# Attention and ternary FFN layer: V made for all groups from a stationary x and kept in memory, output tiles spread over two banks, rounding on ScalarE, FFN written out

## The edit

V is made in group 0 alone, for all four groups at once: a tile has 128 rows of x stationary and the weights of all groups moving, so that it comes out with the rows on the partitions and needs no transpose. Its 16 tiles are split into hi and lo on a stage of two, stored to memory (`v_aside`), and 128 columns of it are fetched for each group and batch. V tiles and output tiles take turns on two banks, in one order laid down for all 64 slots. The V weights lie where half of the residual comes later. The turned probabilities have one buffer where they had two. ScalarE rounds the weights and x where GpSimd did; GpSimd takes the rest. The hardware loops of the FFN and their branches are written out, here for one engine.

```diff
-        resid = sb("resid", [P, B * QT, D])
+        resid = sb("resid", [P, 2 * QT, D])
+        with nc.sbuf_tensor("wv_hi", [P, KT, G * P], F32R) as wv_hi, nc.sbuf_tensor("wv_lo", [P, KT, G * P], F32R) as wv_lo:
+            pass
+        resid_late = sb("resid_late", [P, 2 * QT, D])
...
-        vt = sb("vt", [P, S])
-        v_hi = sb("v_hi", [P, S], F32R)
-        v_lo = sb("v_lo", [P, S], F32R)
+        vals = sb("vals", [P, 2, 2, S], F32R)
+        stage = sb("stage", [P, 2, 2, S], F32R)
         probs = sb("probs", [P, PW])
-        turned = sb("turned", [P, 2, PW])
+        turned = sb("turned", [P, PW])
...
-        K_BANK, V_BANK, Q_BANK, CTX_BANK, OUT_BANK = 3, 4, 5, 6, 7
+        K_BANK, Q_BANK, CTX_BANK = 3, 5, 6
+        TURN_BANKS = (7, 4)
...
+        x1_slots = {12: 0, 13: 1, 14: 2, 15: 3}
+        stats_slots = {7: (0, (0, 1)), 9: (0, (2, 3)), 15: (1, (0, 1))}
+        aggregate_slots = {9: 0}
+        norm_slots = {10: (0, (0, 1)), 11: (0, (2, 3))}
+        tern_slots = {14: (0, 1), 15: (2, 3)}
+
+        amid = {s: [] for s in range(G * N)}
+        behind = {s: [] for s in range(G * N)}
+        for b, t, s, at in ((0, 1, 0, behind), (0, 2, 0, behind), (0, 3, 0, behind), (1, 0, 2, amid), (1, 1, 2, behind),
+                            (1, 2, 3, amid), (1, 3, 3, behind), (2, 0, 4, amid), (2, 1, 4, behind), (2, 2, 5, amid),
+                            (2, 3, 6, behind), (3, 0, 8, behind), (3, 1, 9, amid), (3, 2, 10, behind),
+                            (3, 3, 12, behind)):
+            at[s].append(("v", b, t))
+        for k in range(G * B - 1):
+            s = k * HPG + HPG + 2
+            amid[s].append(("out", k, 0))
+            amid[s + 1].append(("out", k, 1))
+            behind[s + 1].append(("out", k, 2))
+            (amid[s + 2] if k < G * B - 2 else behind[s + 1]).append(("out", k, 3))
+
+        soon = {s: amid[s] + behind[s][:-1] for s in range(G * N)}
+        late = {s: behind[s - 1][-1:] if s else [("v", 0, 0)] for s in range(G * N + 1)}
+        in_turn = [("v", 0, 0)] + [p for s in range(G * N) for p in amid[s] + behind[s]]
+        turn_of = {p: r for r, p in enumerate(in_turn)}
+        N_TURNS = len(in_turn)
...
+        v_aside = nc.dram_tensor("v_aside", (B, P, 2, QT, S), F32).ap()
...
+            def keep_v(p):
+
+                kind, b, t = p
+                if kind == "v":
+                    sp.wait_ge(turn_freed, START + turn_of[p] + 1)
+                    sp.dma_start(v_aside[b][:, :, t, :], stage[:, (b * QT + t) % 2, :, :].bitcast(F32)).then_inc(v_sent[b][t], 16)
+
+            def fetch_v(k):
+
+                g, b = divmod(k, B)
+                if g == 0:
+                    for t in range(QT):
+                        sp.wait_ge(v_sent[b][t], 16)
+                if k >= 2:
+                    sp.wait_ge(ctx_ready, START + (k - 1) * HPG)
+                sp.dma_start(vals[:, k % 2, :, :].rearrange("p l (t c) -> p (l t) c", t=QT).bitcast(F32),
+                             v_aside[b].rearrange("p l t c -> p (l t) c")[:, :, g * P:(g + 1) * P]).then_inc(
+                                 v_landed[k % 2], 16)
...
-                sp.dma_start(aside[par], turned[:, par, :]).then_inc(turn_sent[par], 16)
+                sp.dma_start(aside[par], turned[:]).then_inc(turn_sent[par], 16)
+                for p in amid[head]:
+                    keep_v(p)
...
-            loads = {1: (0, 1), 2: (2, 3), 3: (4,), 6: (5,), 7: (6,), 8: (7,), 9: (8,), 11: (9,)}
-            tern_loads = {12: (3, 4), 15: (5, 6)}
-            resid_loads = {1: 0, 2: 1, 5: 2, 9: 3}
+            loads = {1: (0, 1), 2: (2, 3), 6: (4,), 7: (5,), 8: (6,), 9: (7,), 11: (8,)}
+            tern_loads = {14: (3, 4), 15: (5, 6)}
+            resid_loads = {5: 0, 9: 1, 13: 2, 14: 3}
+            fetches = {0: 1, 1: HPG, 2: 2 * HPG, 3: 3 * HPG + 1} | {k: k * HPG - 2 for k in range(B, G * B)}
+            fetch_at = {s: k for k, s in fetches.items()}
...
-            def round_to(dst, src):
-
-                wide = ones[:, 0:P].unsqueeze(1).to_broadcast([P, 4, P])
-                return nc.gpsimd.tensor_tensor(dst.rearrange("p (a b) -> p a b", b=P),
-                                               src.rearrange("p (a b) -> p a b", b=P), wide, ALU.mult)
...
-                wait_apart()
-                round_to(hi, raw[:, s, :]).then_inc(w_hi_done, 1)
                 pool.wait_ge(w_hi_done, n_hi)
-                nc.gpsimd.tensor_tensor(lo, raw[:, s, :], hi.bitcast(F32), ALU.subtract).then_inc(w_split, 1)
+                nc.gpsimd.tensor_tensor(lo, staged(piece) if phase == "first" else raw_of(order_of(piece, phase, g)),
+                                        hi.bitcast(F32), ALU.subtract).then_inc(w_split, 1)
...
+            def weight_high(piece, g):
+                i = order_of(piece, "loop", g)
+                raw_wait(act, i)
+                copy(parts(piece)[0], raw_of(i)).then_inc(w_hi_done, 1)
...
+            def v_high(p):
+
+                kind, b, t = p
+                if kind == "v":
+                    j = b * QT + t
+                    act.wait_ge(turn_ready, turn_of[p] + 1)
+                    if j >= 2:
+                        act.wait_ge(v_sent[(j - 2) // QT][(j - 2) % QT], 16)
+                    copy(stage[:, j % 2, 0, :], turn_bank(p)).then_inc(v_hi_done, 1)
...
+            def free_bank(p):
+
+                kind, k, t = p
+                if kind == "out":
+                    dve.wait_ge(turn_ready, turn_of[p] + 1)
+                    done = add_out(k % B, t, turn_bank(p))
+                else:
+                    dve.wait_ge(v_hi_done, k * QT + t + 1)
+                    at = stage[:, (k * QT + t) % 2, :, :]
+                    done = low(at[:, 1, :], turn_bank(p), at[:, 0, :])
+                done.then_inc(turn_freed, 1)
...
-                    if n >= 2:
-                        dve.wait_ge(turn_sent[par], 16 * (g * (N // 2) + n // 2))
-                    else:
-                        dve.wait_ge(turn_sent[par], 16 * (g * (N // 2)))
...
+                    if head:
+                        dve.wait_ge(turn_sent[1 - par], 16 * ((head - 1) // 2 + 1))
...
+            def v_tile(to, b, t):
+                at = slice(b * S + t * P, b * S + (t + 1) * P)
+                return product(to, [
+                    t for k in range(KT) for t in (
+                        (xt_hi[:, k, at], wv_hi[:, k, :]), (xt_lo[:, k, at], wv_hi[:, k, :]),
+                        (xt_hi[:, k, at], wv_lo[:, k, :]))])
+
+            def take_turn(p):
+
+                kind, k, t = p
+                r = turn_of[p]
+                if r >= 2:
+                    pe.wait_ge(turn_freed, START + r - 1)
+                if kind == "v":
+                    if t == 0:
+                        x_of(k)
+                    done = v_tile(turn_bank(p), k, t)
+                else:
+                    if t == 0:
+                        pe.wait_ge(ctx_split, START + (k + 1) * HPG)
+                        if k % B == 0:
+                            pe.wait_ge(wd_split, (k // B + 1) * HPG)
+                    done = out_tile(turn_bank(p), k % B, t)
+                done.then_inc(turn_ready, 1)
...
+            take_turn(("v", 0, 0))
...
+                    for p in amid[g * N + n]:
+                        take_turn(p)
+
+                    if n >= 2 or g > 0:
+                        pv(g * N + n - 2, n % 2)
...
-                        pe.wait_ge(vt_copied, g * B + b + 1)
-                        for t in range(QT):
-                            last = nc.tensor.transpose(ps[:, V_BANK, t * P:(t + 1) * P],
-                                                       vt[:, t * P:(t + 1) * P], ident[:])
-                        last.then_inc(v_ready, 1)
...
+                    for p in behind[g * N + n]:
+                        take_turn(p)
...
-            with pe.Fori(0, C) as c:
+            for c in range(C):
```

More of the change, by code:

```diff
@@ L196, in layer @@
         fraw_landed = [sem(f"fraw_landed{i}") for i in range(FRAW)]
+        wv_landed = [sem(f"wv_landed{k}") for k in range(KT)]
+        v_sent = [[sem(f"v_sent{b}{t}") for t in range(QT)] for b in range(B)]
+        v_landed = [sem(f"v_landed{p}") for p in range(2)]
         x_landed = [[sem(f"x_landed{b}{k}") for k in range(KT)] for b in range(B)]
@@ L274, in layer @@
         stored = sem("stored")
-        first = [("k", 0, 0), ("q", 0, 0), ("v", 0, 0), ("q", 0, 1), ("q", 0, 2), ("q", 0, 3)]
+        first = [("k", 0, 0)] + [("q", 0, h) for h in range(HPG)]
         x_pieces = [("x", b, k) for b in range(B) for k in range(KT)]
+        v_pieces = [("v", 0, k) for k in range(KT)]
         current = [("d", 0, h) for h in range(HPG)]
-        ahead = [("k", 1, 0), ("q", 1, 0), ("v", 1, 0), ("q", 1, 1), ("q", 1, 2), ("q", 1, 3)]
+        ahead = [("k", 1, 0)] + [("q", 1, h) for h in range(HPG)]
@@ L283, in layer @@
         PER_G = len(current) + len(ahead)
-        assert PER_G % RAW == 0
         N_FIRST = len(first)
```

(163 more changed lines are left out.)

231 lines of the change are left out of this document (92 added, 139 removed).

## The program it belongs to

```python
# x (4, 512, 512) f32; 16 heads in 4 groups (4 heads share one K and V), head size 128
q  = einsum('bsh,he->bse', x, w_q).reshape(b, sq, 4, 4, 128)
kv = einsum('bsh,he->bse', x, w_kv); k, v = split(kv, 2, axis=-1)   # 4 groups x 128 each
scores = where(causal, einsum('bqgpd,bkgd->bgqpk', q, k) * 128 ** -0.5, -inf)
ctx = einsum('bgqpk,bkgd->bqgpd', softmax(scores), v)
x = layernorm(x + einsum('bse,eh->bsh', ctx, w_dense))
wu, wg, wd = (clip(round(w / s), -1, 1) * s with s = mean(|w|) + 1e-8, for each weight)   # 2048 wide
x = layernorm(x + einsum('bse,de->bsd', silu(x @ wu.T) * (x @ wg.T), wd))
```

## Where the time went without the edit

| | |
|---|---|
| median of 3 runs | 1088.3 us |
| profiled execution, and its span | 1087.92 us, 1086.0 us |
| PE busy (weight loads) | 1053.4 us, 97% (891.1 us, 82%) |
| DVE busy | 760.5 us, 70% |
| ACT busy | 449.0 us, 41% |
| POOL busy | 416.7 us, 38% |
| DMA | 132.95 MB, mean 122 GB/s |
| share of the chain that ended last | PE 87%, DVE 6%, DMA 2%, ACT 2%, issue 2%, POOL 1% |

### Its profile

The page is one execution under the profiler, slowest core; times in us unless marked ns, Lnnn a source line. Parts: engine busy times, 40 slices in busy tenths (PEclk is TensorE's granted clock), DMA queues, the critical chain, the costliest instruction groups (busy, mean ns, idle before and its releaser), DMA issues.

```text
span 1086.0 us, 15832 instructions
## 1 busy us (share of the span) xinstructions
PE 1053.4 (97%) x5078; PEld 891.1 (82%) x5078; DVE 760.5 (70%) x2125; ACT 449.0 (41%) x1066; POOL 416.7 (38%) x304
## 2 busy tenths in 40 slices
PE   7799999999999999999999998989999999999997
PEld 6588888888888888888888887868887888788885
DVE  6888777777777777777778888775664355445656
ACT  4555554554555555545544444332322222222220
POOL 6685355363355344345436324450242022213101
PEclk9899999999999999999999999999999999999999
DMA  7866654555644555554453343411021011011022
GB/s 252 248 199 193 218 165 141 181 168 158 177 151 146 166 175 175 170 160 151 130 177 116 122 121 117 148 57 40 1 78 39 0 48 48 19 35 42 10 77 77
DMA packets 72306, 132.95 MB, mean 122 GB/s; under 512 B 7728, under 2 KB 40496, under 8 KB 72240
## 3 DMA queue, kind: packets, MB, share of 16 engines
q1 hardware_dynamic: 65328, 119.57, 35.6%
q10 hardware_dynamic: 6912, 12.59, 3.9%
HBM read 85.98 MB, written 46.14 MB: 122 GB/s over the span
## 4 chain that ended last, share of the span: by engine, by line
PE 87%; DVE 6%; DMA 2%; ACT 2%; issue 2%; POOL 1%; SPq 0%; POOLq 0%; DVEq 0%; ACTq 0%
PE ps L1107 65%; PE ps L1333 10%; PE ps L1142 10%; DVE probs L870 1%; POOL raw L525 1%; ACT probs L651 1%; DMA fraw<-in_w_down 1%; PE ps L1215 1%; DVE turned L881 1%; PE ps L1281 1%; DVE stats L764 0%; PE ps L1185 0%; DVE resid L785 0%; DVE probs L917 0%; DMA resid<-in_x_t 0%
## 5 line engine op out<-in xcount | busy, mean ns | idle before, releaser
L501 POOL TENSOR_TENSOR pt_lo<-pt_lo,pt_hi 128x512 fp32r<-128x512 f32 (+1 forms) x128 | 199.8, 1582 | 356.5 <-ACT pt_hi L604 356.5
L651 ACT ACTIVATE probs<-probs,negmax 128x128 f32<-128x128 f32 (+3 forms) x256 | 140.9, 552 | 233.7 <-DVE negmax L922 233.7
L525 POOL TENSOR_SCALAR raw<-fraw,nthr 128x512 f32<-128x512 f32 x48 | 79.1, 1657 | 208.1 <-DMA fraw<-in_w_gate 133.3
L1107 PE MATMUL ps<-xt_hi,wa_lo 128*128 128x512 f32 x384 | 150.2, 391 | 0.0
L1107 PE MATMUL ps<-xt_lo,wa_hi 128*128 128x512 f32 x384 | 150.1, 391 | 0.0
L1107 PE MATMUL ps<-xt_hi,wa_hi 128*128 128x512 f32 x384 | 149.9, 390 | 0.0
L881 DVE STREAM_TRANSPOSE turned<-probs 128x256 f32<-128x256 f32 (+1 forms) x384 | 136.0, 380 | 2.2
L917 DVE CUSTOM_DVE_ANT_0 probs<-ps,mask 128x256 f32<-128x256 f32 (+2 forms) x192 | 105.0, 552 | 3.7 <-PE ps L1107 1.0
L870 DVE TENSOR_SCALAR probs<-probs,rinv 128x128 f32<-128x128 f32 (+3 forms) x256 | 107.2, 440 | 0.0
L1107 PE MATMUL ps<-wd_hi,mid_hi 128*128 128x512 f32 x256 | 102.1, 399 | 0.8 <-DVE resid L761 0.8
L1107 PE MATMUL ps<-kt,qt_hi 128*128 128x256 f32 (+2 forms) x384 | 102.1, 355 | 0.0
(11 more groups left out here) (134 smaller groups left out, 2326.8 us busy)
## 6 DMA issues: line engine op xcount, KB each, us to landing
aside<-turned SPq DMA_DIRECT2D x64, 640.0 KB, 3.0
pt_lo<-aside SPq DMA_DIRECT2D x256, 160.0 KB, 3.1
resid<-in_x_t SPq DMA_DIRECT2D x16, 256.0 KB, 6.0
raw<-in_w_q SPq DMA_DIRECT2D x16, 256.0 KB, 4.5
fraw<-in_w_up ACTq DMA_DIRECT2D x16, 256.0 KB, 4.4
raw<-in_w_dense SPq DMA_DIRECT2D x16, 256.0 KB, 4.3
resid<-in_x SPq DMA_DIRECT2D x4, 1024.0 KB, 7.8
fraw<-in_w_gate ACTq DMA_DIRECT2D x16, 256.0 KB, 2.7
```

What stands on the lines that cost most here:

```text
L501: nc.gpsimd.tensor_tensor(to, to.bitcast(F32), in_quarters(pt_hi[:, :], lo, hi).bitcast(F32), ALU.subtract).then_inc(pt_split, 1)
L525: nc.gpsimd.tensor_scalar(below[m % len(below)], fraw[:, m % FRAW, :], nthr[:, which:which + 1], None, ALU.is_lt).then_inc(below_done, 1)
L651: nc.scalar.activation(t, t, ACT.Exp, bias=negmax[:, n % 2, i:i + 1], scale=SCALE, accum_out=rowsum[:, n % 2, i:i + 1]).then_inc(exp_done, 1)
L1107: last = mm(bank_ap, w, v, start=n == 0, stop=n == len(terms) - 1)
```

## Forecast, written ahead of the run

TensorE was taken to set the pace where the change acts. 13 + 14 - 33 - 7 = -13 us, with about 3 us lost at the end and 0.5 us from the FFN, gave about -10.5 us: 1078 us, range 1068 to 1087.

## Measured

Change in run time: -0.39%.

The changed kernel takes 1085.3 us (median of 7 runs, 1082.9 to 1086.1) beside 1088.5 us of the kernel before (median of 7 runs too): ratio 0.9961, 95% interval 0.9951 to 0.9971, so 4.2 us faster (0.0039 x 1088.5). The forecast was 1078 us, 10.5 us faster, within 1068 to 1087 us: the time lies in that range, and the gain is less than half of the forecast one.

The account below looks back on a forecast made before the run.

Parts of the forecast that it names:

- What bounds the kernel: Where the change acts: TensorE sets the pace, four heads every 42.68 us, and 39.5 us after the change.
- VectorE's pace of 10 us a head: From 15.25 to 55.21 us VectorE paces the heads; four later heads at 39.5 us come close to this pace.
- less contention from GpSimd: Groups 1 to 3: VectorE is disturbed less by GpSimd because ScalarE now rounds the weights; no separate size given.
- The opening: Group 0: first scores about 4 us later, head 4 near 68 us rather than 55, then +14 us for V tiles.
- TensorE's free time in the first heads: From 15.25 to 55.21 us: TensorE needs some 28 us, so about 12 us are free for V tiles.
- Groups 1 to 3 up to head 49: Groups 1 to 3: twelve products less give -33 us and 15 transposes less give -7 us.
- The end of attention: End of group 3: TensorE already waits for VectorE's qt_lo, so the last batch's saving, about 3 us, is lost.
- The FFN: FFN: the written-out loop gives perhaps 0.5 us.
- The strongest way to the other side: VectorE and ScalarE hold group 0's heads near 13.5 us, later ones at 10.6: 1095 us; chance of slower 0.09.

## Afterwards

### Why the prediction was wrong, and where it was right

**The cause of the measured time.** The change is 4.2 us faster (ratio 0.9961) because two small gains are left. The FFN loops written out alone, in the kernel before, give 2.7 us (ratio 0.9975). The changed kernel with its loops put back is 2.1 us faster than before (ratio 0.9981); that is all that V made at once, the shared turns and ScalarE's rounding bring net, and no run separates these three. Inside this net are large terms of both signs: in the profiled executions +27.4 us up to head 13, -35.6 us from there to head 63, and +9.1 us from head 63's scores to the last output tiles.

**What bounds the kernel: right.** The forecast took four heads at 42.7 us with TensorE as the limit, and 39.5 us once V's product and its transposes are gone. The trace of after has 39.49 us from head 28 to head 32. VectorE's pace of 10 us a head, that of the opening of the kernel before, did not hold groups 1 and 2. That VectorE would have less contention from GpSimd came true in part only: its divisions fell from a mean of 440 to 392 ns, but it was blocked behind GpSimd's split in other places, and its busy time rose from 760.5 to 767.1 us.

**The opening: right, and it could have been had back.** Forecast were +13 us at head 4 and +27 us when all of V is made, because the fourth V tile waits for a stage that is stored behind head 0's transfers. Measured were +16.0 us at head 4 and +27.4 us at head 13. The first scores came 2.3 us later, not 4. ScalarE waits 11.2 us for stores of V up to 75 us. With four places for the first four tiles in place of two, the kernel took 1080.9 us, by the ratios 5.1 us less. The other 12 products of V that moved here are real work, 12 x 2.74 = 32.9 us, less 1.4 us of transposes (three sets of four up to head 13). Of TensorE's free time in the first heads, estimated at 12 us, the changed kernel put 4.1 us to use (32.9 - 1.4 - 27.4).

What replaced the stage's wait was V's way through memory: a store of 6.17 us and a fetch of 6.60 us for 512 KB each, one behind the other. The Trainium skill, DMA: Bandwidth & Descriptors, section "Anatomy of one DMA", measures a transfer issued from GpSimd at about 2.0 us fixed plus its bytes over 436 GB/s; by that, 512 KB would take an estimated 3.2 us. These transfers, issued by SyncE while others were in flight, took longer: over the changed kernel the median is 4.7 us for a store and 5.7 us for a fetch, so the measured values are the ones to plan with.

**Groups 1 to 3 up to head 49: somewhat over-sized.** Forecast were 40 us back, from 12 products of V and 15 sets of transposes less. Measured from head 13 to head 63 were 35.6 us, but 3.1 us of that is an output tile and four transposes that the new order puts behind head 63's scores. Up to head 49, where both kernels have done the same tiles, 9 products and 9 sets of transposes are gone, 28.8 us, and 24.7 us came back. Most of the difference can be read: the step into group 1, from head 15 to head 16, takes 13.9 us where a batch's longest step is 11.9 us, with TensorE waiting 1.7 us, and W_dense, now split in one slot, makes TensorE wait twice for GpSimd, 1.5 us in all, and once more in group 3.

**The end of attention: the step that failed.** The forecast let only the last batch lose its saving, about 3 us, because TensorE already waits there for VectorE. In fact most of what group 3 saves is lost. From head 49's scores to the last output tiles TensorE has 10.1 us less to do (3 products of V and 4 sets of transposes), but the stretch went from 190.4 to 188.7 us, 1.7 us shorter. With the FFN loops put back, and the attention unchanged, it took 186.6 us, so 6 to 8 us of the 10.1 are lost, not 3. TensorE's waits in that stretch rose from 8.5 to 13.2 us.

The losses come together at the last head. Its scores came 8.2 us earlier, 3.1 of them by the work put off, but VectorE took them up only 2.2 us earlier, since two ternary weights that the change moved from slot 12 to slot 14 stood ahead of them and waited 3.2 us for GpSimd's comparisons. The last turn of a bank then held TensorE for 5.7 us. From these scores to the last output tiles the changed kernel took 9.1 us more than before: about 3.1 us are the work put off, 3.7 us longer waits (8.2 beside 4.5), and 2.4 us the matmuls that ran slowly behind the wait (5.11 us in place of 2.74).

With GpSimd's comparisons put ahead of its split, the kernel took 1082.2 us, by the ratios 4.0 us less; with the four places as well 1076.5 us, 9.9 us less. So the two losses are separate. That 1076.5 us lies near the forecast of 1078 is chance, as the forecast had counted the opening's loss and this kernel has part of it taken away. The forecast had read the right wait: in the kernel before TensorE waited 4.0 us for VectorE's qt_lo, done at 675.47 us plus 0.70 us. What it had wrong is how far ahead of that wait a lead of TensorE is lost, and that the diff moves work of VectorE on this path. Not the cause is that batch 1's statistics and normalisation stand behind the last scores: moved ahead, on top of both edits, they gave 1078.5 us (ratio 0.9889, interval 0.9869 to 0.9909, which overlaps 0.9853 to 0.9887 without them). What sets the rest of the loss in group 3 stays open.

**The FFN: mis-sized.** It was put at 0.5 us and gives 2.2 to 2.7 us. In the looped form TensorE waits at the start of three chunks for the second down weight, 1.7 us in all; the chain there in the kernel before was

```profile
830.25 0.75 DVE wa_hi L802
...
831.16 2.59 DMA fraw<-in_w_down
...
834.02 2.04 POOL raw L525
...
836.09 1.18 DVE wa_lo L802
```

and with the loops written out, in the kernel before, waits of 0.5 us are left, 1.2 us less. From the last output tiles to the end that trace is 1.8 us shorter (358.1 beside 359.9), and the changed kernel's is 1.5 us shorter than with its loops put back (357.2 beside 358.7). What goes beyond the waits is not explained.

**The strongest way to the other side**, heads of group 0 held near 13.5 us and later ones at 10.6, came about in the opening alone: the first four heads ran at 13.7 us, the later ones of group 0 at 11.9, and those of groups 1 and 2 at 9.9.

### What to carry to other kernels

Work moved from a saturated stretch into an idle one pays only if the queues of the other engines let it run there. Here a stage of two and a store in line behind another transfer left 4.1 of an estimated 12 us of free TensorE time to be used. A lead of the bounding engine is worth what the next engine can follow: before a saving is counted to the end of a stage, look at who is waited for last there. A lead read at one instruction counts only if both kernels have done the same work by then. When a change has several parts, time the humblest alone; here the written-out loop was worth as much as the rebuilt V.

### What the runs showed of the hardware that was not expected

- VectorE is blocked by GpSimd in some of its instructions. The scaling of four numbers a partition in the softmax (negmax) takes 0.17 us as a rule; in 22 of 64 heads of the changed kernel it took over 1 us, and in none before. In this pair it ends as GpSimd's split ends, at 323.2 us:

```profile
322.06 1.13 DVE L1029 TENSOR_SCALAR negmax<-rowmax 128x4 f32<-128x4 f32 x1
```

```profile
320.06 3.10 POOL L573 TENSOR_TENSOR pt_lo<-pt_lo,pt_hi 128x512 fp32r<-128x512 f32 x2 [1.80 <-ACT pt_hi L714]
```

  A ternary weight of 128x512 took 1.88 us beside GpSimd's split and 0.74 us after it. The effect went both ways: VectorE's divisions fell from a mean of 440 to 392 ns with no edit of their own, as GpSimd's busy time fell from 416.7 to 367.5 us, while negmax rose from a mean of 247 to 549 ns; the block transposes stayed at 380 and 384 ns. This agrees with the Trainium skill, GPSIMD Engine Reference, section "Specifications", by which GpSimd's SBUF interfaces are shared with VectorE.
- After a stall TensorE was slow for a while. In the changed kernel the granted clock was 1.00 from 682.0 to 691.7 us; behind the wait of 5.7 us it was 0.55 from 697.4 to 702.5 us, close to the lower of its two levels (1.2 of 2.4 GHz), and 1.00 again from 702.5 us. The 12 matmuls at 697.42 us took 5.11 us, against 2.74 us in the steady part. Here a late release cost more than its wait.
- The kernels that keep V in memory and have an edit on top spread more: 4.0 to 6.4 us between the fastest and the slowest of four or five runs, as 1073.9 to 1080.3 us with four V places and the comparisons ahead. The kernel before spread by 3.5 us in 17 runs, the changed kernel by 3.2 us in seven. One fetch of V that took 6.60 us in one run and 4.99 us in another may be part of it; the rest was not traced.
